# Sorted rows summed through two PSUM banks, layer 2 split over two chunks, and read-backs issued by ScalarE

## The chip, the cores and the metric

One core of one Trainium2 chip runs the whole program. The metric is the device time of one execution in microseconds, the median of several.

## The reference, cut to what matters

```python
# 6250 nodes of 256, 100000 edges; src is random, dst is sorted
h = relu(layernorm(x))
hn = h @ node_w + node_b
env = 0.5 * (cos(d * pi / 10) + 1) * (d < 10)
r = exp(-0.5 * ((d[:, None] - centers) / (abs(widths) + 1e-5)) ** 2) * env[:, None]   # 64 wide
r = silu(r @ rbf_w1 + rbf_b1) @ rbf_w2 + rbf_b2
W = silu(r @ filt_w1 + filt_b1)
W = silu(W @ filt_w2 + filt_b2) @ filt_w3 + filt_b3                                    # 256 wide
msg = hn[dst] * W
agg = segment_sum(msg, src)                                                            # by node
g = h + agg
out = (g - mean(g)) / sqrt(var(g) + 1e-5) * ln_g + ln_b
return x + out * sigmoid(out @ gate_w + gate_b)
```

## The kernel before, in words

Five engines run one program each, tied by semaphores that are counted. The order on every engine is written out, and each engine, its DMA issues too, works strictly in that order.

**Start.** Ten groups of 640 nodes go through layer norm, ReLU and the product with node_w; the results go to a table in HBM (hn_tab). DVE counts how many edges of each of three spans fall in each block of 128 nodes (`count`, one instruction for a block); from this `tables` works out where each block's messages will lie in HBM (by_node). Rows of by_node that nothing will fill are zeroed, 49 of the transfers by GpSimd's queue (L544 to L546, from 105.4 us on, the last at 167.1 us; the gathers start at 168.0 us), and the distances of superchunks 2 and 3 are issued by SP's queue from 130.9 to 135.9 us.

**Edge loop.** An edge is in a tile of 128, a tile in a chunk of 512, a chunk in a superchunk of 1024; there are 196 chunks and 98 superchunks. `edge_loop` takes one chunk a step and four steps a turn, the first two turns written out, the rest as hardware loops. In step t each engine works on three chunks at once: layer 2 of t (L817; weights of two layers are folded into it), layer 3 of t-1 (L833), and the last layer of t-2 (L850). Layers 2 and 3 have two PSUM banks each (z2, z3) for the two halves of the 256 outputs, layer 1 has z1, the last layer wps. After each layer ScalarE writes SiLU twice, as float32 and rounded (L677, L678, L689, L690), and DVE subtracts the two into a remainder (`rest`, L1132), so that three products with rounded halves stand for a float32 product (`TERMS`). DVE multiplies the last layer's output by the gathered rows of hn_tab (L1148) and works out each edge's rank in its block (`targets`, L1083 to L1094). GpSimd gathers eight tiles a superchunk (L552) and scatters the messages of the superchunk before last to by_node (L564), in turn.

**Sums.** From turn 26 on (`PH_IT`) the loop also sums the rows that lie in by_node, eight quads (of four tiles) a turn: SP's queue reads a quad back (L461, `loads`) after it has waited for the sums of the quad four earlier (L465), DVE makes a 0/1 mask from the rows' node numbers (`picks`, L1108), PE multiplies mask by rows (`sums`, L797) two tiles at a time into the bank cps, and DVE adds each tile's result to the running sums (`add`, L1119), at an address which it loads from a table (L1116). PE waits for the two adds before it fills cps again. Four such halves of quads stand in a step, at fixed places between the layers. `two` is SP's work in a turn for distances and indices, and `loads` follows it in SP's queue. The rows of the third span can be read only after all scatters; its 64 quads are summed after the loop (L862 and L1199), with the banks z2 and z3 in turn. The last ten groups then get the final layer norm and the gate.

## Time and the profile before

| what | us |
|---|---|
| median of 3 runs (3557.23 to 3562.0) | 3559.93 |
| profiled execution | 3554.14 |
| its span, first to last instruction | 3552.5 |
| start, to the third superchunk of GpSimd | 189.9 |
| edge loop without sums, till PE's branch into turn 26 | 1283.6 |
| turns 26 to 36 of the edge loop | 1283.6 to 2066.4 |
| turns 37 to 47 | 2066.4 to 2898.8 |
| turn 48, end of the pipeline, last scatters (96.8) | 2898.8 to 2995.6 |
| last 64 quads summed | 2995.6 to 3433 |
| final layer norm and gate (119.5) | 3433 to 3552.5 |

Over the span PE is busy 2620.7 us (74%), DVE 1967.2 (55%), GpSimd 1680.2 (47%), ScalarE 1411.5 (40%). The table's edges are the loops' branches or first matmuls of a stage. Engines are PE (TensorE; PEld loads its weights), DVE (VectorE), ACT (ScalarE), POOL (GpSimd) and SP (SyncE); a name with q is the engine's instruction queue. "L797" is a line of the kernel. PEclk is the granted clock of TensorE as a share of 2.4 GHz.

### The profile page before, as it was taken

To read this page: it belongs to the slowest core of one execution; us is meant where nothing else is said; L and a number is where in the kernel's file an instruction comes from. 1 tells how busy PE (TensorE), PEld (TensorE's weight loads), DVE (VectorE), ACT (ScalarE), POOL (GpSimd) and SP (SyncE) were. 2 spreads that over 40 slices of the span, in tenths; PEclk is the share of its full clock that TensorE was granted. 3 is DMA by queue.
4 is the path that set the end of the run, shared out by engine and by line. 5 is a ranking of instruction groups with operands and counts; after the bars stand their busy time and mean duration, and the time that the engine had idled before them with its cause. 6 is when DMAs were issued, how large, how long until landed. Compare 5 with 4: busy or idle time off the path is not lost.

```text
span 3552.5 us, 52087 instructions
## 1 busy us (share of the span) xinstructions
PE 2620.7 (74%) x11926; PEld 1980.0 (56%) x11926; DVE 1967.2 (55%) x4839; ACT 1411.5 (40%) x2232; POOL 1680.2 (47%) x1628
## 2 busy tenths in 40 slices
PE   4759888888888878887778776777777775555556
PEld 3547666666666656665666555555555564333335
DVE  7377555555555556655565655555555553333358
ACT  3638666666666643344434333343333331000002
POOL 0366777777777775354444534434433543000000
PEclk9779999999999988998999998898888897555568
DMA  7545555555433344444443444334334433222213
GB/s 226 178 113 164 173 169 161 164 166 166 132 121 121 123 157 161 128 135 148 133 140 127 160 126 133 121 114 143 129 121 126 128 105 120 79 79 79 79 59 120
DMA packets 339042, 473.23 MB, mean 133 GB/s; under 512 B 68289, under 2 KB 261729, under 8 KB 338946
## 3 DMA queue, kind: packets, MB, share of 16 engines
q1 hardware_dynamic: 247602, 243.20, 23.0%
q0 software_dynamic: 77616, 215.46, 18.3%
q10 hardware_dynamic: 13728, 13.67, 1.2%
q14 instruction: 81, 0.66, 0.1%
q8 instruction: 15, 0.25, 0.0%
HBM read 304.68 MB, written 167.47 MB: 133 GB/s over the span
## 4 chain that ended last, share of the span: by engine, by line
POOL 20%; issue 19%; PE 18%; DVE 16%; DVEq 15%; DMA 4%; SPq 1%; POOLq 1%; ACT 0%; ACTq 0%
DVEq L1116 12%; POOL by_node L564 11%; POOL work L552 10%; PE cps L797 6%; DMA x_sb<-by_node 4%; DVE agg L1119 3%; DVE pick_all L1108 3%; PE z3a L833 3%; DVE a_p L1132 2%; PE z3b L833 2%; PE z2a L797 2%; PE z L790 2%; PE z3a L797 2%; DVEq L1119 1%; DVE seen L1089 1%
## 5 line engine op out<-in xcount | busy, mean ns | idle before, releaser
L552 POOL DMA_INDIRECT work<-hn_tab,dst_c x784 | 815.6, 1040 | 714.8 <-DMA dst_c<-dst_cols 463.0
L564 POOL DMA_INDIRECT by_node<-work,target x784 | 836.3, 1067 | 451.0 <-issue 436.8
L797 PE MATMUL cps<-x_sb,pick_all 128*128 128x256 f32 x1472 | 458.8, 439 | 395.0 <-DVE agg L1119 210.7
L1119 DVE TENSOR_TENSOR agg<-agg,cps 128x256 f32 x736 | 309.1, 420 | 639.0 <-PE cps L797 377.3
L797 PEld LDWEIGHTS cps<-x_sb,pick_all 128*128 128x128 f32 x1472 | 277.2, 207 | 516.2 <-DVE agg L1119 374.8
L1132 DVE TENSOR_TENSOR a_p<-stage,a_p 128x512 fp32r<-128x512 f32 x784 | 507.9, 686 | 54.5 <-ACT a_p L678 28.4
L677 ACT ACTIVATE stage<-z2a,b_sb 128x512 f32<-128x512 f32 x196 | 134.4, 686 | 808.5 <-PE z2a L817 777.1
L833 PE MATMUL z3a<-a_p,f_p 128*128 128x512 f32 x1176 | 447.5, 526 | 0.0
L850 PE MATMUL wb<-f_p,a_p 128*128 128x256 f32 x2352 | 363.1, 302 | 0.0
L850 PE MATMUL wa<-f_p,a_p 128*128 128x256 f32 x2352 | 360.6, 300 | 0.0
L833 PEld LDWEIGHTS z3a<-a_p,f_p 128*128 128x128 f32 x1176 | 275.3, 239 | 144.2 <-issue 83.9
L850 PEld LDWEIGHTS wb<-f_p,a_p 128*128 128x128 f32 x2352 | 320.0, 198 | 10.8
L850 PEld LDWEIGHTS wa<-f_p,a_p 128*128 128x128 f32 x2352 | 319.0, 198 | 12.4 <-issue 2.8
L833 PE MATMUL z3b<-a_p,f_p 128*128 128x512 f32 x1176 | 317.0, 407 | 0.0
L1146 DVE TENSOR_SCALAR work<-src_c 128x2 int32<-128x2 int32 x392 | 70.4, 180 | 422.5 <-DMA by_node<-work,target 363.2
L833 PEld LDWEIGHTS z3b<-a_p,f_p 128*128 128x128 f32 x1176 | 238.9, 203 | 57.4
L689 ACT ACTIVATE stage<-z3a,fb_sb 128x512 f32<-128x512 f32 x196 | 137.1, 699 | 237.4 <-PE z3a L833 230.3
L1108 DVE TENSOR_TENSOR pick_all<-x_sb,iota_f 128x512 f32<-128x512 int32 x248 | 164.8, 687 | 95.1 <-DMA x_sb<-by_node 93.8
L817 PE MATMUL z2a<-a_p,w_p 64*128 64x512 f32 x588 | 200.4, 449 | 19.9 <-DVE a_p L1124 19.4
L607 ACT ACTIVATE work<-z 128x512 f32<-128x512 f32 x20 | 12.0, 599 | 506.9 <-PE z2b L737 505.4
L847 PE MATMUL wb<-bias_parts,ones_bf 96*128 96x256 bf16 x392 | 112.9, 288 | 111.0 <-DVE work L1148 111.0
L817 PE MATMUL z2b<-a_p,w_p 64*128 64x512 f32 x588 | 178.0, 411 | 0.0
(173 smaller groups left out, 3724.4 us busy)
## 6 DMA issues: line engine op xcount, KB each, us to landing
x_sb<-by_node SPq DMA_DIRECT2D x248, 528.0 KB, 3.9
work<-dist SPq DMA_DIRECT2D x196, 128.0 KB
work<-env_d SPq DMA_DIRECT2D x196, 128.0 KB
by_node<-zeros SPq DMA_DIRECT2D x16, 1056.0 KB, 6.9
by_node<-zeros SPq DMA_DIRECT2D x98, 132.0 KB
x_sb<-x SPq DMA_DIRECT2D x20, 640.0 KB, 5.2
work<-hn_tab,dst_c POOLq DMA_INDIRECT x784
by_node<-work,target POOLq DMA_INDIRECT x784, 2.5
```

What stands on the lines that cost most here:

```text
L552: pool.indirect_dma_start(out=hn_g[q][j // 2][:, (j % 2) * HID:(j % 2 + 1) * HID], out_offset=None, in_=hn_tab, in_offset=bass.IndirectOff ...
L564: pool.indirect_dma_start(out=by_node, out_offset=bass.IndirectOffsetOnAxis(ap=target[q][:, j:j + 1], axis=0), in_=mrow[q][:, j, :], in_of ...
L677: act.activation(a2[m], z2[m][:], ACT.Silu, bias=b23_sb[:, m:m + 1])
L689: act.activation(a3[m], z3[m][:], ACT.Silu, bias=fb2_sb[:, m:m + 1])
L797: i = nc.tensor.matmul(bank[:, e * HID:(e + 1) * HID], pick[slot][:, 2 * half + e, :], ph[slot][:, 2 * half + e, 0:HID], start=True, stop= ...
L817: i = nc.tensor.matmul(z2[m][:], w23_p[wi][part, m * P:(m + 1) * P], a1_p[q][ai][part, :], start=term == 0, stop=term == 2)
L833: i = nc.tensor.matmul(z3[m][:], f2_p[wi][:, kk, m * P:(m + 1) * P], a2_p[c1][ai][:, kk, :], start=kk + term == 0, stop=kk + term == 3)
L850: i = nc.tensor.matmul(o, a3_p[c2][ai][:, kk, tile * P:(tile + 1) * P], f3_p[wi][:, kk, :], start=False, stop=kk + term == 3)
L1108: V.tensor_tensor(pick[slot], ph[slot][:, :, HID:HID + 1].bitcast(I32).to_broadcast([P, 4, P]), again(iota_f[:], 4, P), ALU.is_equal).then ...
L1116: at = ve.value_load(win_row[0:1, bass.ds(tile, 1)], min_val=0, max_val=NB * HID)
L1119: V.tensor_tensor(node, node, bank[:, e * HID:(e + 1) * HID], ALU.add).then_inc(add_ready, 1)
L1132: V.tensor_tensor(a_p[k % 2][1][:, m, :], a[m], a_p[k % 2][0][:, m, :].bitcast(F32), ALU.subtract).then_inc(done, 1)
```

## The change

The sums go through two banks, cps and z1, two tiles in each; a tile is waited for and added by itself, and DVE's eight adds of a step stand between its other work. PE may be four tiles ahead of the adds in the loop and eight after it. Layer 1 writes to z2[0]. In step t layer 2 does the first half of chunk t and the second half of chunk t-1, term by term in turn, each with semaphores of its own; layer 3 begins with the half that is ready. The last layer's two halves stand at the start and the end of a step, and so do their products, the second a step later. Read-backs in the loop are issued by ScalarE's queue, two at the end of each step, each after a wait for the sums of its ring slot. The 49 zero fills move from GpSimd's queue to SP's, ahead of the distances of superchunks 2 and 3; SP fetches distances and the first index list a turn earlier. Five turns are written out in place of two, and the counts of spans 1 and 2, till now in one piece after step 7, are spread over steps 8 to 19. The spans change from 23/14/12 turns to 24/14/11, so 60 quads are left for after the loop; there the masks are made two quads ahead.

```diff
-ENDS = (23, 37, N_SUPER // 2)
+ENDS = (24, 38, N_SUPER // 2)
-QUADS = (112, 72, 64)
+QUADS = (112, 72, 60)
+UNROLLED = 5
+AHEAD = 8
+        sum_bank = [cps, z1]
...
-            for t in range(8):
+            for t in range(4 * UNROLLED):
...
+            sp.wait_ge(tab_v, 2)
+            sp.wait_ge(zero_fix, 16 * 8)
+            for b in range(NB):
+                first = sp.value_load(zero_a[0:1, b:b + 1], min_val=0, max_val=(N_TILES + 3 * NB - 1) * P)
+                sp.dma_start(by_node[bass.ds(first, P), :], zeros[:]).then_inc(zero_var, 16)
...
+                if j % 4 == 0:
+                    pool.wait_ge(rcol_ready, s * 2 + j // 4 + 1)
...
+            def reload(n, i):
+                act.wait_ge(seg_ready, 4 * (quad(n, i) + 1))
+                act.dma_start(ph[i % RING], quad_v[quad(n, i + RING)]).then_inc(ph_in[i % RING], 16)
...
+                if ph_on and (not isinstance(t, int) or k < 2):
+                    for i in range(2 * k, 2 * k + 2):
+                        reload(n, i)
...
+            def sums(tile, i, slot, bank, half, behind):
+                if i == 0:
+                    pe.wait_ge(pick_ready, tile[0] + 1)
+                pe.wait_ge(add_ready, tile[1] - i % 2 - behind + 2 + AHEAD)
+                nc.tensor.matmul(bank[:, half * HID:(half + 1) * HID], pick[slot][:, i, :], ph[slot][:, i, 0:HID],
+                                 start=True, stop=True).then_inc(seg_ready, 1)
...
+                for term, (wi, ai) in enumerate(TERMS):
+                    for m, (c, kc, done) in enumerate(((t, k, z2a_ready), (t - 1, (k + 3) % 4, z2b_ready))):
+                        if exists(c):
+                            part = slice(kc % 2 * R, kc % 2 * R + R)
+                            i = nc.tensor.matmul(z2[m][:], w23_p[wi][part, m * P:(m + 1) * P], a1_p[kc // 2][ai][part, :],
                                                  start=term == 0, stop=term == 2)
+                some_sums(range(0, 2))
...
+                weights_of(0)
+                some_sums(range(2, 4))
...
+                some_sums(range(4, 8))
+                weights_of(1)
...
+            def add(tile, bank, half):
+
+                at = ve.value_load(win_row[0:1, bass.ds(tile, 1)], min_val=0, max_val=NB * HID)
+                node = agg[:, bass.ds(at, HID)]
+                ve.wait_ge(seg_ready, tile - half + 2)
+                ve.wait_ge(add_ready, tile + AHEAD)
+                V.tensor_tensor(node, node, bank[:, half * HID:(half + 1) * HID], ALU.add).then_inc(add_ready, 1)
...
+                def sum_of(i):
+                    if ph_on:
+                        add(quad(n, 2 * k + i // 4) * 4 + i % 4, sum_bank[i % 4 // 2], i % 2)
...
+                if exists(t - 3):
+                    product(t - 3, n, k - 3, 1)
+                if exists(t):
+                    rest2(t, k, 0, a2a_ready, lo2a_ready)
+                if exists(t - 1):
+                    rest2(t - 1, k + 1, 1, a2b_ready, lo2b_ready)
+                sum_of(0)
+                if exists(t - 2):
+                    product(t - 2, n, k - 2, 0)
+                sum_of(1)
...
+                sum_of(2)
                 if k % 2 == 1:
                     s = n * 2 + k // 2
                     if exists(s, N_SUPER):
                         targets(s, n, k // 2)
...
+                sum_of(3)
+                if exists(t - 1):
+                    rest3(t - 1, k + 1, 0)
+                    sum_of(4)
+                    rest3(t - 1, k + 1, 1)
+                    sum_of(5)
+                if ph_on and (exists(t + 1) or k < 3):
+                    picks(quad(n, 2 * k + 2), 2 * k + 2, use(n, 2 * k + 2))
+                    sum_of(6)
+                    picks(quad(n, 2 * k + 3), 2 * k + 3, use(n, 2 * k + 3))
+                    sum_of(7)
...
+            def last_sums(it, more):
                 for i in range(RING):
                     q = it * RING + Q_FIRST[2] + i
+                    for e in range(4):
+                        if e == 2 and (more or i + 2 < RING):
+                            picks(q + 2, (i + 2) % RING, it + (Q_FIRST[2] + i + 2) // RING)
+                        j = (4 * i + e) % 8
+                        add(q * 4 + e, (z2 + z3)[j // 2], j % 2)
```

## Rows read from the trace of the kernel before

**Rows 1.** Busy time of the engines in stretches of the span.
```profile
core 0: us, PE busy (x) PEld busy (x) DVE busy (x) ACT busy (x) POOL busy (x), PEclk, DMA share, GB/s
...
316.00:1283.60 967.60, 818.69 (x4207) 626.03 (x4206) 545.51 (x1205) 600.08 (x942) 752.46 (x707) 0.93 0.48 153
1283.60:2066.40 782.80, 616.63 (x2804) 466.90 (x2803) 464.95 (x1053) 304.30 (x467) 393.23 (x375) 0.90 0.44 140
2066.40:2898.80 832.40, 615.61 (x2756) 470.64 (x2755) 453.80 (x1022) 299.75 (x458) 363.41 (x351) 0.87 0.40 127
...
2995.60:3433.00 437.40, 227.98 (x512) 151.01 (x512) 146.96 (x319) 0.00 (x0) 0.00 (x0) 0.57 0.26 76
```
**Rows 2.** Waits from 1283.6 to 2066.4 us: total, times, longest.
```profile
POOL work L552 <- DMA dst_c<-dst_cols: 226.5, 11, 22.7
DVE agg L1119 <- PE cps L797: 179.8, 109, 3.5
...
DVE agg L1119 <- DVE agg L1119: 75.5, 166, 0.7
...
DVE pick_all L1108 <- DMA x_sb<-by_node: 34.5, 22, 2.3
...
PEld z3a L833 <- issue: 18.2, 44, 0.5
PEld z2a L817 <- issue: 14.6, 44, 0.3
```
**Rows 3.** Chain of work from 2519 to 2527 us, its long pieces.
```profile
2520.39 3.25 issue
2523.84 2.24 issue
```
**Rows 4.** Waits from 2066.4 to 2898.8 us.
```profile
DVE agg L1119 <- issue: 79.3, 32, 7.9
```
**Rows 5.** Instructions in order of time, one quad of the last stage.
```profile
3151.72 0.42 DVE L1119 TENSOR_TENSOR agg<-agg,z2b 128x256 f32 x1 [0.56 <-DVE agg L1119]
3152.63 0.42 DVE L1119 TENSOR_TENSOR agg<-agg,z2b 128x256 f32 x1 [0.48 <-DVE agg L1119]
3152.97 0.68 DVE L1108 TENSOR_TENSOR pick_all<-x_sb,iota_f 128x512 f32<-128x512 int32 x1
...
3153.78 2.07 PE L797 MATMUL z3a<-x_sb,pick_all 128*128 128x256 f32 x4 [3.21 <-DVE pick_all L1108]
```
**Rows 6.** PE's instructions in one step with sums at the full clock.
```profile
2947.09 0.94 PE L850 MATMUL wb<-f_p,a_p 128*128 128x256 f32 x6
2948.61 1.10 PE L797 MATMUL cps<-x_sb,pick_all 128*128 128x256 f32 x4 [0.58 <-DVE agg L1119]
2949.64 0.97 PE L817 MATMUL z2a<-a_p,w_p 64*128 64x512 f32 x3
2950.45 0.86 PE L817 MATMUL z2b<-a_p,w_p 64*128 64x512 f32 x3
...
2953.08 1.74 PE L833 MATMUL z3a<-a_p,f_p 128*128 128x512 f32 x6
2954.66 1.53 PE L833 MATMUL z3b<-a_p,f_p 128*128 128x512 f32 x6
```
**Rows 7.** The line that issues read-backs, durations in ns; time to landing.
```profile
L461 SPq DMA_DIRECT2D x_sb<-by_node x248: 372/373/850, 1271.3 to 3403.8; - x124
...
DMA to landing us min/median/max: 3.4/3.9/8.4
```
**Rows 8.** SP's like zero fills in the loop; GpSimd's first gather and scatter.
```profile
703.97 16.40 SPq L492 DMA_DIRECT2D by_node<-zeros  x14
...
167.99 1.01 POOL L552 DMA_INDIRECT work<-hn_tab,dst_c  x1 [0.37 <-issue]
...
191.39 1.00 POOL L564 DMA_INDIRECT by_node<-work,target  x1 [0.31 <-issue]
```
**Rows 9.** GpSimd around DVE's counts.
```profile
273.14 0.98 POOL L552 DMA_INDIRECT work<-hn_tab,dst_c  x1 [18.56 <-DVE work L1148]
282.15 1.29 POOL L564 DMA_INDIRECT by_node<-work,target  x1 [8.04 <-issue]
```

More of the change, by code:

```diff
@@ L471, in landed, with two @@
                         sp.wait_ge(scat[q][pair], 32 * (supers // 2))
+            def two(n, more=True, dist_more=True):
+                src_of(n * 2, 0)
+                dst_of(n * 2 + 1, n, 1)
+                src_of(n * 2 + 1, 1)
+                if more:
+                    dst_of(n * 2 + 2, n + 1, 0)
+                if dist_more:
+                    for q in range(2):
+                        distances(n * 2 + 4 + q, q)
             for s in range(2, 4):
+                distances(s, s % 2)
+            dst_of(2, 1, 0)
+            for s in range(4, 6):
                 distances(s, s % 2)
@@ L789, in layer1 @@
                     pe.wait_ge(hT_ready, N_GROUPS)
-                nc.tensor.matmul(z1[:], w1_sb[:], r_in[q][:], start=True, stop=True).then_inc(z1_ready, 1)
-            def sums(q, slot, half, bank, free):
-                pe.wait_ge(pick_ready, q + 1)
-                pe.wait_ge(add_ready, free)
-                for e in range(2):
-                    i = nc.tensor.matmul(bank[:, e * HID:(e + 1) * HID], pick[slot][:, 2 * half + e, :],
-                                         ph[slot][:, 2 * half + e, 0:HID], start=True, stop=True)
-                i.then_inc(seg_ready, 1)
+                wait_past(pe, a2a_ready, s * 2)
@@ L820, in step @@
-                half(0)
+                        for i in which:
+                            q = quad(n, 2 * k + i // 4)
+                            sums((q, q * 4 + i % 4), i % 4, (2 * k + i // 4) % RING, sum_bank[i % 4 // 2], i % 2, 4)
+                if exists(t) and k % 2 == 0:
+                    pe.wait_ge(a1_ready, n * 2 + k // 2 + 1)
+                    pe.wait_ge(lo1_ready, n * 2 + k // 2 + 1)
+                if exists(t):
+                    wait_past(pe, a2a_ready, t)
+                if exists(t - 1):
+                    wait_past(pe, a2b_ready, t - 1)
@@ new lines, in step, with weights_of @@
+                some_sums(range(0, 2))
+                c2 = k % 2
+                def weights_of(pair):
+                    if not exists(t - 2):
+                        return
+                    if pair == 0:
+                        pe.wait_ge(a3_ready, t * 2 - 2)
+                        pe.wait_ge(lo3_ready, t * 2 - 2)
+                    wait_past(pe, msg_ready, t * 2 - 5 + pair)
+                    for i2 in range(2):
+                        tile = pair * 2 + i2
+                        o = wps[pair][:, i2 * HID:(i2 + 1) * HID]
+                        nc.tensor.matmul(o, ones_bf[:], bias_parts[:, 0, :], start=True, stop=False)
+                        for kk in range(2):
+                            for term, (ai, wi) in enumerate(TERMS):
+                                i = nc.tensor.matmul(o, a3_p[c2][ai][:, kk, tile * P:(tile + 1) * P], f3_p[wi][:, kk, :],
+                                                     start=False, stop=kk + term == 3)
+                    i.then_inc(w_ready, 1)
@@ L941, in rest_of_tables @@
             def rest_of_tables():
-                ve.wait_ge(cnt_step, 4 * 8 + 1)
-                for g in (1, 2):
-                    count(g, range(NB))
                 tables(1, (1, 2))
@@ L1137, in messages, with product @@
+            def product(c, n, k, pair):
                 s_half = k % 2
@@ L1172, in step @@
                         basis(n * 2 + 2 + i, i)
-                if exists(t - 1):
-                    rest(t - 1, k + 1, a3_ready, a3, a3_p, w_ready, lo3_ready)
-                if exists(t - 2):
-                    messages(t - 2, n, k - 2, lambda: half(2))
-                else:
-                    half(2)
-                half(3)
-                if ph_on and (exists(t + 1) or k < 3):
-                    for i in range(2):
-                        picks(quad(n, 2 * k + 2 + i), 2 * k + 2 + i, use(n, 2 * k + 2 + i))
+                sum_of(2)
                 if k % 2 == 1:
```

226 lines of the change are left out of this document (95 added, 131 removed).

## The prediction

> **What bounds the kernel now.** I read the stages first [rows 1]. From 316 to 1283.6 us the edge loop runs without sums; from 1283.6 to 2898.8 (its turns 26 to 47) it also sums sorted rows; from 2995.6 to 3433 only sums are left. The edges of the stages are the loops' own branch instructions.
>
> Without sums GpSimd sets the pace: busy 752.46 of 967.6 us, and ahead of each of its 707 instructions stand 0.30 us of issue, 212 us together. That is all of it.
>
> With sums no engine is full. DVE is busy 464.95 us in turns 26 to 36, 42.3 a turn, and PE 616.63, 56.1 a turn, where a turn lasts 71.2 us. The waits say why [rows 2]: DVE waits 179.8 us, 16.3 a turn, for a matmul into cps, 6.9 between two adds and 3.1 for rows to land. PE in turn waits for DVE's adds. One PSUM bank goes to and fro, four tiles a step in pairs, and neither engine can run ahead. Turns 37 to 47 last 75.7 us, 4.5 more, with the same work. The chain of work shows 3.25 and 2.24 us of "issue" around a branch of DVE's queue [rows 3], and the waits 79.3 us of it in these turns [rows 4]. This is the fetch of code after a branch: no releaser, once a turn, at one place.
>
> In the last stage a quad (four tiles) takes 437.4/64 = 6.83 us. Its rows [rows 5] show a relay: two adds 0.91 us apart, 0.34 to the mask ("pick"), 0.81 to the first matmul, 2.07 for one pair at the lower clock, and then the adds again. The mask of the next quad is made only after the last add of this one, so PE is never ahead.
>
> **The change, part by part.**
>
> *Last stage.* Masks are made two quads ahead, PE may run eight tiles ahead of the adds, and 60 quads are left for 64. DVE alone then counts. An add follows an add by 0.91 us, of which 0.42 is the add; the rest is the register load of its address and the waits, and these stay. With the wait for the sum at every tile it is 0.98 (0.56 idle in place of 0.48 [rows 5]). A quad is two add intervals and the one over the quad's edge at 0.98, 0.34 to the mask and 0.95 from the mask to the next add: 4.23 us. PE needs 4.14 for the quad at 1.2 GHz and 2.3 at 2.4, so it is just covered. 60 x 4.25 + 8 to fill = 263 us for 437.4: 174 less. Bounds: 4.0 a quad (waits hidden), and 5.0 if PE at 1.2 GHz and DVE hold each other up by turns: 248 to 308 us.
>
> *Loop with sums.* Two banks (z1 is free since layer 1 goes into z2a), each tile its own step, and the adds are strewn between DVE's other work. What a turn must hold:
> PE, from one step at 2.4 GHz [rows 6]: layer 2 1.7, four pairs of sums at 1.10 4.4, layer 3 3.1, the last layer 3.4 (four times 0.84, what a tile adds), and layer 1 (1.0) in odd steps: 12.6 and 13.6 a step, 52.4 a turn. Measured are 56.1 at a clock of 0.90, a factor of 1.07.
> DVE: 42.3 busy and some 0.3 us for each of 32 address loads that other work does not hide: 52.
> GpSimd: 32 instructions and their issue, 44 us. ScalarE: 27.7, and what moves to it, below.
> Nothing reaches 71; what is left is the order. The longest way round goes through odd steps. From the end of layer 2: two activations 1.4, the second half and its remainder to 3.3, add 0.9, product 0.7, add 0.9, remainder of layer 1 0.6, add 0.9, the ranks of the edges 3.1, add 0.9: 11.3. Only then may PE sum the last pair (1.1), do the second half of the last layer (1.7) and layer 2 again (1.7): 15.8. Even steps have no ranks and are PE's, 12.6. With the factor 1.07 on PE's parts 16.1 and 13.5, 59.2 a turn; PE's issue ahead of layers 2 and 3 adds (18.2 + 14.6)/11 = 3.0 [rows 2], and 32 single waits of 0.05 us add 1.6. I take 64 us.
> The fetch stall stays where the code falls badly. The same body had none in turns 26 to 36 and had it in 37 to 47, so I expect it in one of the two loops, half of it covered by PE's new lead: 1.6 us a turn on average. Together 65.6 x 22 = 1443 us for 1615.2: 172 less. Bounds: PE's own 56.1 plus 3.0, 59 a turn, 1298; and 73.4, no gain.
>
> The Trainium skill (Runtime: NRT & Kernel Launch, Instruction fetch mechanics) says that an engine holds two blocks of 256 instructions and that a taken branch out of that window waits for a fetch. A turn of DVE's loop issues some 355 instructions, by my count of the queue's rows, and a few dozen more after the change; such a body lies in two blocks or in three, which fits a stall in one loop and none in the other. By the rule a longer body falls into three blocks more often, so both loops could stall: that is the first rival below.
>
> *Transfers.* 184 read-backs leave SP's queue for ScalarE's, two at the end of each step. One costs 0.37 us of queue and lands after 3.9 [rows 7]. With its register work and the wait I count 1.2 us a step on ScalarE, behind its last activation. ScalarE waits there until the step's last sum is done, and next needs layer 2 of the next step, which PE finishes 1.7 + 1.7 us later: hidden. If two issues took over 3.4 us, every step would grow by the rest. The rows are wanted as masks a step later, some 14 us, against 8.4 at the most to land: the 3.1 us a turn of waiting for rows goes (inside the 64). What was behind these waits in SP's queue, the indices of the gathers, comes earlier: GpSimd's idle 226.5 us for dst_c [rows 2] vanish, and bring nothing, since it has over 25 us a turn to spare.
>
> *Zero fills.* 49 transfers leave GpSimd's queue for SP's. SP's like ones cost 16.40/14 = 1.17 us each [rows 8], so 57 us, and behind them in the queue stand the distances of superchunks 2 and 3. These are needed by ScalarE in step 0, and are issued till about 173 in place of 136 us; with some 5 us to land ScalarE, and all behind it, waits 40 us. GpSimd can gather from about 130 in place of 168, but its first scatter needs the ranks and messages of superchunk 0, four steps of the fill after 178, which I put at 209 in place of 191 [rows 8]: 18 later.
>
> *Counts.* The 98 counts that stopped DVE for 30 us, and GpSimd for 18.56 + 8.04 [rows 9], are spread over steps 8 to 19, three us a step. GpSimd's step there is 11, DVE's work 6.2 + 3.1: hidden. 26.6 less. With the 18 of the zero fills 9 less in all. If the cover failed in those twelve steps, it would cost some 15 us.
>
> Layer 2 split over two steps, the low-order bits in one instruction for four tiles, and the wait for them on GpSimd's queue: a gain of at most 0.1 us of DVE and a cost of at most 0.1 us of GpSimd per superchunk, 5 us over the loop; counted at nothing. The steps between the loop and the last stage (96.8 us) and the last 119.5 stay.
>
> **Sum.** 174 + 172 + 9 = 355 off the profiled execution's 3554.1: 3199. The median of the runs lies 5.8 above that execution, so 3205.
>
> **Rivals.**
> 1. The fetch stall stays in both loops and is not covered, and the way round is as long as the odd step at the lower clock: 64 + 5.5 = 69.5 a turn, 1529. For it: every add, mask and remainder waits behind DVE's queue, as it did in turns 37 to 47 (4.5 in full). Against: PE may now be a bank ahead. 3205 + 86 = 3291. Chance 0.24.
> 2. The ranks do not hold PE up and the loop is PE's: 59 a turn, 1298. For it: the clock was 0.93 where PE was densest [rows 1]. Against: at most four tiles of lead. 3205 - 145 = 3060. Chance 0.2.
> 3. Slower. ScalarE's queue is now in the ring: its two waits for sums at the end of a step come before the activations of the next. If an issue there took so long that every one of the 88 steps grew, the change would lose once a turn lasts (1615.2 + 183)/22 = 81.7 us, 4.4 us a step above my 16.1 + 13.5 and extras, so issues of some 3.9 us each. The longest issue on SP was 0.85 [rows 7]. At 5 us each a step grows by 6.6, 580 us in all less the 355 and the time is about 3790. Chance 0.03.
> 4. The last stage keeps its relay because PE stays at 1.2 GHz, where four tiles need 4.14 us: up to 5.0 a quad, 45 more. It goes with any of the others; inside the range.
>
> My forecast's chance is 0.5, with a range of its own of 3140 to 3270 (a turn of 63 to 68 us), and 0.03 is left for what I did not see. The range of all reaches to rival 2 below, 3060, half of which lies under it, and above to rival 1 with rival 4, 3345: some 0.18 is left out. A difference of 0.2%, 7 us, is about what a measurement here can tell from no change; only rival 3 and a loop without gain together with a failed last stage end near or beyond it: faster 0.95, same 0.01, slower 0.04.
>
> **What would show it.** In the last stage, DVE's adds 0.9 to 1.0 us apart without a wait for PE, 4.2 us a quad. In the loop, turns of 64 us, waits of PE for DVE's adds only in odd steps behind the ranks, ScalarE's issues of 0.4 us, GpSimd never idle for dst_c. At the start, ScalarE idle till about 178 for the distances, the first scatter near 209, and no gap of GpSimd near 260. Wrong I would be if the turns stay at 70 or more, with "issue" in both loops of DVE, if masks wait for rows, or if ScalarE's queue shows long issues.

## The result and the profile after

The changed kernel takes 3005.18 us, the median of four runs (3002.51 to 3012.18), for 3559.05 before (3557.23 to 3562.0, four runs): a ratio of 0.8446, 95% interval 0.8431 to 0.8462. It is 554 us faster where 355 were forecast, and lies 55 us below the range. The profiled execution took 3012.18 us with a span of 3010.4, so the spans differ by 542.1 us.

First the stages again, the view of [rows 1] for the changed kernel. The sums now start at 1261.9 us (turn 26), the loop's last branch is at 2559.3, and the last stage runs from 2648 to 2891.

```profile
core 0: us, PE busy (x) PEld busy (x) DVE busy (x) ACT busy (x) POOL busy (x), PEclk, DMA share, GB/s
...
316.00:1261.90 945.90, 748.42 (x4153) 588.74 (x4152) 554.89 (x1215) 591.77 (x924) 731.49 (x701) 0.90 0.48 153
1261.90:1969.80 707.90, 599.27 (x3039) 470.15 (x3038) 512.18 (x1095) 326.61 (x508) 423.45 (x402) 0.91 0.57 171
1969.80:2559.30 589.50, 491.13 (x2508) 382.36 (x2508) 416.58 (x895) 270.11 (x420) 336.28 (x320) 0.93 0.54 163
...
2648.00:2891.00 243.00, 160.71 (x477) 99.64 (x475) 136.28 (x300) 0.00 (x0) 0.00 (x0) 0.84 0.45 131
```

Against before: up to turn 26 21.7 us less, the 22 turns with sums 1297.4 for 1615.2, so 317.8 less, the steps between the loop and the last stage 88.7 for 96.8, 8.1 less, and the last stage 243.0 for 437.4, 194.4 less. Together that is 542.0, all of the difference.

A turn with sums takes 58.97 us in the mean of all 22. The edge at 1969.8 is one of DVE's queue, the others are PE's; by PE's own branches (its queue's rows, the last one of the loop at 2559.3) the turns are not equal:

```profile
L379 PEldq COMPARE_BRANCH  x1: 221/221/221, 1332.9 to 1332.9; - x1
L379 PEldq COMPARE_BRANCH  x1: 215/215/215, 1965.9 to 1965.9; - x1
```

Turn 26 takes 71.0 us, as PE waits 10.1 us once for the first mask. Turns 27 to 37 take 57.5 each and turns 38 to 47 59.3, so 1.8 more. Read in the same way, the kernel before took 69.6 in turns 27 to 37 and 77.1 in turns 38 to 47 (PE's branches at 1362.3, 2127.7 and 2898.8), so its two loops lay 7.5 us a turn apart and not 4.5.

The waits of the 22 turns (total, times, longest) answer to [rows 2]:

```profile
POOL by_node L567 <- DVE target L1185: 307.9, 41, 12.2
...
PE z L818 <- DVE agg L1146: 182.5, 86, 3.5
...
DVE a_p L1151 <- ACT a_p L672: 34.6, 44, 0.8
...
DVE agg L1146 <- PE z L818: 29.6, 100, 0.8
...
DVE agg L1146 <- PE cps L818: 12.4, 23, 0.9
...
DVE pick_all L1137 <- DMA x_sb<-by_node: 8.3, 2, 6.4
```

DVE waited 16.3 us a turn for PE before and waits 1.9 now ((29.6 + 12.4)/22). PE still waits for DVE, and almost only at one of its two banks: z, whose adds stand around the ranks. GpSimd no longer waits for indices. It waits for the ranks ("target"), with time to spare.

PE's rows show where in a step that wait is. The four steps of one turn, each from one start of layer 2 (L839) to the next, are an odd one of 16.38 us, an even one of 11.33, an odd one of 17.12 and an even one of 13.21, 58.04 together; the first two are shown more fully:

```profile
1666.20 0.49 PE L839 MATMUL z2a<-a_p,w_p 64*128 64x512 f32 x1
1666.21 0.50 PE L839 MATMUL z2b<-a_p,w_p 64*128 64x512 f32 x1
...
1667.10 1.13 PE L818 MATMUL cps<-x_sb,pick_all 128*128 128x256 f32 x4
...
1670.59 1.02 PE L811 MATMUL z2a<-work,w_sb 128*128 128x512 f32 x2
...
1678.44 2.07 PE L818 MATMUL z<-x_sb,pick_all 128*128 128x256 f32 x4 [3.17 <-DVE agg L1146]
...
1682.58 0.50 PE L839 MATMUL z2a<-a_p,w_p 64*128 64x512 f32 x1
...
1683.48 1.13 PE L818 MATMUL cps<-x_sb,pick_all 128*128 128x256 f32 x4
1684.44 0.28 PE L856 MATMUL wa<-bias_parts,ones_bf 96*128 96x256 bf16 x1
...
1686.11 1.02 PE L818 MATMUL z<-x_sb,pick_all 128*128 128x256 f32 x4
1686.79 1.04 PE L878 MATMUL z3a<-a_p,f_p 128*128 128x512 f32 x3
...
1689.76 1.03 PE L818 MATMUL cps<-x_sb,pick_all 128*128 128x256 f32 x4
1691.17 1.13 PE L818 MATMUL z<-x_sb,pick_all 128*128 128x256 f32 x4 [0.39 <-DVE agg L1146]
1692.14 0.28 PE L856 MATMUL wb<-bias_parts,ones_bf 96*128 96x256 bf16 x1
...
1693.91 0.50 PE L839 MATMUL z2a<-a_p,w_p 64*128 64x512 f32 x1
...
1706.01 2.07 PE L818 MATMUL z<-x_sb,pick_all 128*128 128x256 f32 x4 [3.03 <-DVE agg L1146]
...
1711.03 0.79 PE L839 MATMUL z2a<-a_p,w_p 64*128 64x512 f32 x1
...
1724.24 0.50 PE L839 MATMUL z2a<-a_p,w_p 64*128 64x512 f32 x1
```

Two things are to be seen. The matmuls of layer 2 come in pairs that start 0.01 us apart, so that the next work starts 0.90 us after the first of the six; [rows 6] had them one after another, 0.97 and 0.86. And behind the wait of 3.17 us the two sums take 2.07 us in place of 1.13: PE had stood idle, and the rows after it are those of 1.2 GHz. From there to layer 2 it is 4.14 us, where the same work takes 2.74 in the even step (1691.17 to 1693.91); in the other odd step it is 5.02 (1706.01 to 1711.03).

The longer even step, from 1711.03 on, is not set by PE's work alone. ScalarE has to load a table before its first activation behind layer 2:

```profile
1712.65 1.28 ACT L688 ACT_TABLE_LOAD   x1 [6.05 <-PE z2a L839]
```

DVE's remainder waits for that activation (3.44 us in all, till 1715.34), and PE waits 0.19 and 1.31 us for two of the adds behind it.

DVE's rows of the same odd step name what PE waited for:

```profile
1673.19 0.69 DVE L1151 TENSOR_TENSOR a_p<-stage,a_p 128x512 fp32r<-128x512 f32 x1 [0.80 <-ACT a_p L672]
1674.42 0.42 DVE L1146 TENSOR_TENSOR agg<-agg,z 128x256 f32 x1 [0.54 <-issue]
1674.76 0.16 DVE L1112 TENSOR_SCALAR which<-src_c 128x8 int32<-128x8 int32 x1
...
1677.57 0.20 DVE L1123 TENSOR_TENSOR run<-run,seen 128x49 f32<-128x49 f32 x1
1677.96 0.42 DVE L1146 TENSOR_TENSOR agg<-agg,z 128x256 f32 x1 [0.19 <-issue]
```

The ranks (L1112 to L1123) stand between two adds out of the bank z. The second ends at 1678.38, 11.28 us after layer 2 gave way to the first sums (1667.10), where the forecast had 11.3, and PE starts 0.06 us later. But DVE had stood idle on the way: at 1673.19 it had waited 0.80 us for ScalarE's activation of layer 1, which PE's layer 1 (L811, 1670.59) releases, and the waits above have this 44 times, once in each odd step.

In the last stage [rows 5], DVE's rows are now close together (a mask, then adds):

```profile
2723.54 0.68 DVE L1137 TENSOR_TENSOR pick_all<-x_sb,iota_f 128x512 f32<-128x512 int32 x1
2724.31 0.42 DVE L1146 TENSOR_TENSOR agg<-agg,z2b 128x256 f32 x1
2725.24 0.42 DVE L1146 TENSOR_TENSOR agg<-agg,z2b 128x256 f32 x1 [0.51 <-PE z2a L818]
2726.27 0.42 DVE L1146 TENSOR_TENSOR agg<-agg,z3a 128x256 f32 x1 [0.61 <-DVE agg L1146]
...
2728.23 0.42 DVE L1146 TENSOR_TENSOR agg<-agg,z3b 128x256 f32 x1
...
2730.70 0.42 DVE L1146 TENSOR_TENSOR agg<-agg,z2a 128x256 f32 x1 [1.00 <-PE z3a L818]
```

An add follows an add by 0.93 or 1.03 us, and a quad takes 3.92 (2724.31 to 2728.23); where PE falls to 1.2 GHz, as in the row with 1.00 us of idle, it is 4.5. The mean is 243.0/60 = 4.05.

At the start ScalarE waits 35.74 us for the distances, till 171.88 us. GpSimd's first gather is at 128.40, and this is its first scatter [rows 8]:

```profile
205.44 1.00 POOL L567 DMA_INDIRECT by_node<-work,target  x1 [12.09 <-DVE work L1180]
```

### The profile page after: what moved, and what is told of

Same layout as the page of the kernel before. It is cut to its first block, busy times and chain, and to the rows that moved or that the text cites. A ratio compares the mean times of both kernels' runs of the same rounds, so it can differ in the third digit from the quotient of the medians.

```text
span 3010.4 us, 52963 instructions
## 1 busy us (share of the span) xinstructions
PE 2331.3 (77%) x11894; PEld 1800.4 (60%) x11894; DVE 1965.8 (65%) x4623; ACT 1405.1 (47%) x2232; POOL 1642.8 (55%) x1579
## 3 DMA queue, kind: packets, MB, share of 16 engines
q10 hardware_dynamic: 108768, 111.00, 12.8%
## 4 chain that ended last, share of the span: by engine, by line
PE 26%; POOL 21%; issue 19%; DVE 14%; DVEq 9%; ACT 3%; SPq 3%; DMA 3%; POOLq 1%; ACTq 0%
POOL by_node L567 11%; POOL work L553 10%; DVEq L1142 7%; PE z L818 6%; PE wb L859 5%; PE wa L859 4%; PE z2a L839 3%; DVE agg L1146 3%; PE cps L818 3%; PE z2a L811 2%; DMA by_node<-work,target 1%; DVE seen L1118 1%; DVE st L1011 1%; ACT a_p L672 1%; PE wb L856 1%
## 5 line engine op out<-in xcount | busy, mean ns | idle before, releaser
L878 PE MATMUL z3a<-a_p,f_p 128*128 128x512 f32 x1176 | 405.4, 455 | 20.3 <-DVE a_p L1157 20.3
L859 PE MATMUL wa<-f_p,a_p 128*128 128x256 f32 x2352 | 398.4, 320 | 0.0
L818 PE MATMUL z<-x_sb,pick_all 128*128 128x256 f32 x736 | 230.3, 441 | 187.2 <-DVE agg L1146 186.9
L878 PEld LDWEIGHTS z3a<-a_p,f_p 128*128 128x128 f32 x1176 | 230.3, 202 | 115.7 <-issue 57.9
L818 PEld LDWEIGHTS z<-x_sb,pick_all 128*128 128x128 f32 x736 | 141.9, 213 | 237.1 <-DVE agg L1146 222.2
L856 PE MATMUL wa<-bias_parts,ones_bf 96*128 96x256 bf16 x392 | 118.3, 302 | 169.9 <-DVE a_p L1164 145.4
L839 PE MATMUL z2a<-a_p,w_p 64*128 64x512 f32 x588 | 198.5, 446 | 34.6 <-DVE a_p L1151 33.1
L818 PE MATMUL cps<-x_sb,pick_all 128*128 128x256 f32 x736 | 202.5, 398 | 21.2 <-DVE agg L1146 11.2
L1146 DVE TENSOR_TENSOR agg<-agg,z 128x256 f32 x368 | 154.8, 421 | 83.7 <-issue 35.3
L1175 DVE TENSOR_SCALAR work<-src_c 128x4 int32<-128x4 int32 x196 | 47.5, 242 | 243.5 <-DMA by_node<-work,target 243.3
L1146 DVE TENSOR_TENSOR agg<-agg,cps 128x256 f32 x368 | 155.0, 421 | 70.9 <-issue 30.9
```

The source lines that it names most:

```text
L818: nc.tensor.matmul(bank[:, half * HID:(half + 1) * HID], pick[slot][:, i, :], ph[slot][:, i, 0:HID], start=True, stop=True).then_inc(seg_r ...
L839: i = nc.tensor.matmul(z2[m][:], w23_p[wi][part, m * P:(m + 1) * P], a1_p[kc // 2][ai][part, :], start=term == 0, stop=term == 2)
L856: nc.tensor.matmul(o, ones_bf[:], bias_parts[:, 0, :], start=True, stop=False)
L859: i = nc.tensor.matmul(o, a3_p[c2][ai][:, kk, tile * P:(tile + 1) * P], f3_p[wi][:, kk, :], start=False, stop=kk + term == 3)
L878: i = nc.tensor.matmul(z3[m][:], f2_p[wi][:, kk, m * P:(m + 1) * P], a2_p[c1][ai][:, kk, :], start=kk + term == 0, stop=kk + term == 3)
L1146: V.tensor_tensor(node, node, bank[:, half * HID:(half + 1) * HID], ALU.add).then_inc(add_ready, 1)
```

## The experiments

The theory after the result, A: a way round through DVE's ranks holds the odd steps, as forecast; the second bank and the lead of the masks carry the gain; and the loop beat the forecast because PE's share of a step was put too high. The rivals were that PE's side-by-side matmuls in layer 2 explain the miss, that the queue of the read-backs matters by itself, and that the stall of DVE's code fetch was behind the unequal turns.

**1. The ranks, one add later.** In odd steps the ranks (and the counts) stand behind the fourth add in place of ahead of it.

```
                 sum_of(2)
-                if k % 2 == 1: ... targets(s, n, k // 2)
-                sum_of(3)
+                sum_of(3)
+                if k % 2 == 1: ... targets(s, n, k // 2)
```

> The changed kernel, but in odd steps DVE works out the ranks after the fourth add and not ahead of it. The trace shows PE waiting 3.0 us in each odd step for the add that stands behind the ranks. Theory A (ring through the ranks): the odd steps lose these 3 us, until the next ring closes; a turn of 53 to 56 us in place of 59, -65 to -130 us. Rival B (PE's own work sets 59 us a turn, as the second rival of the prediction had it): within 10 us of the changed kernel.

2909.82 us (2904.73 to 2912.64), ratio 0.8166 (0.8144 to 0.8188), 95 less than the changed kernel. A turn takes 54.3 us ((2460.3 - 1264.9)/22). So a way round through the ranks is real and held the odd steps. PE's rows show what is late next, the mask for the first sums of the step after the ranks; the wait at z has shrunk from 3.17 us to 0.43:

```profile
1664.36 1.13 PE L818 MATMUL z<-x_sb,pick_all 128*128 128x256 f32 x4 [0.43 <-DVE agg L1146]
...
1669.93 1.13 PE L818 MATMUL cps<-x_sb,pick_all 128*128 128x256 f32 x4 [1.87 <-DVE pick_all L1137]
```

**2. The ranks between the two masks** at the end of the odd step, two adds behind them.

```
                     picks(quad(n, 2 * k + 2), ...)
+                    ranks()
                     sum_of(6)
```

> The changed kernel with the ranks of the edges moved further back than in the run with the ranks behind the fourth add: they now stand between the two masks at the end of the odd step, with two adds behind them. Theory A (the run before it was held up in odd steps by the mask that the next step's first sums wait for, 1.9 to 2.1 us, and by the half clock after it): a turn of 50 to 53 us in place of 54.3, total 2820 to 2880. Rival B (what is left is PE's own work, 47.8 us busy a turn, and the wait only moves to the second bank): within 15 us of 2910. Rival C (the adds behind the ranks hold up the second pair of the next step): above 2925.

2888.91 us (2884.43 to 2889.96), ratio 0.8099 (0.8079 to 0.8119). A turn takes 52.8 us in the mean, within A's bounds; the total is 9 above A's, since the stage without sums grew by 12.5 us (turn 26 is entered at 1274.4): there GpSimd sets the pace. Its waits for the ranks in that stage grew from 3.8 to 8.4 us only, so most of the 12.5 us stays open. The window of the 22 turns:

```profile
1274.40:2436.60 1162.20, 1026.87 (x5545) 800.38 (x5544) 912.88 (x1981) 597.20 (x928) 751.97 (x719) 0.99 0.61 186
```

The same 5545 matmuls kept PE busy for 1090.40 us in the changed kernel at a clock of 0.92 (the view of its 22 turns), and for 1026.87 here at 0.99. PE is thus busy 63.5 us less, beside the 135.2 us that the loop gained; the waits of 3 us are gone. That all of the 63.5 went into the loop's time is not shown, as PE does not hold every step.

What this run shows besides is what the fetch stall costs once the ranks are out of the way. PE's branches, with the entry at 1274.4 and the end at 2436.6 from the window:

```profile
L379 PEldq COMPARE_BRANCH  x1: 231/231/231, 1337.1 to 1337.1; - x1
L379 PEldq COMPARE_BRANCH  x1: 215/215/215, 1887.7 to 1887.7; - x1
```

Turns 27 to 37 take 50.1 us and turns 38 to 47 54.9. The gap behind DVE's branch (nothing runs on DVE, and no releaser is named) is 0.2 to 0.4 us in the first and 2.8 to 3.0 in the second, from the end of turn 38 on; turn 38 itself still takes 50.7. In experiment 1 it is 51.9 and 56.3. That the stall is the whole of this difference is not shown, but it comes with it.

**3. One bank.** Both pairs of sums go to cps, a sum two tiles behind its adds in place of four.

```
-        sum_bank = [cps, z1]
+        sum_bank = [cps, cps]
...
-                            sums(..., sum_bank[i % 4 // 2], i % 2, 4)
+                            sums(..., sum_bank[i % 4 // 2], i % 2, 2)
```

> The changed kernel with one PSUM bank for the sums in the loop (cps for all four pairs) and so PE at most two tiles ahead of the adds; single adds and their places stay. Theory A (the second bank and the lead it gives are what ended the waits of PE and DVE for each other): a pair of sums waits for adds that stand behind a product or a remainder, steps of 18 us in place of 14.7, +250 to +330 us. Rival C (it is the single adds strewn between other work that did it, the bank adds little): under +80 us.

3703.96 us (3699.09 to 3711.93), ratio 1.0402 (1.0373 to 1.0431): 699 more than with two banks, more than twice what A expected, and slower than the kernel before. A turn takes 89.3 us. PE's rows show pairs waiting, in their place in the queue, for two adds that DVE makes behind other work, and layer 3 and the last layer wait behind them; one of them:

```profile
1717.03 1.13 PE L818 MATMUL cps<-x_sb,pick_all 128*128 128x256 f32 x4 [3.21 <-DVE agg L1146]
```

The strewn adds are good with a lead of a bank and bad without one: the kernel before, with one bank and its adds in pairs, needed 73.4. So two banks are not a gain beside the new order; the order rests on them. The other half, two banks with the adds left in pairs, was not run, so how much the second bank would give by itself stays open.

**4. The masks of the last stage late.** A quad's mask is made right before its own adds, with the eight tiles of lead kept.

```
-                        if e == 2 and (more or i + 2 < RING):
-                            picks(q + 2, (i + 2) % RING, ...)
+                        if e == 0:
+                            picks(q, i, ...)
```

> The changed kernel, but after the loop the mask of a quad is made right before its own adds, not two quads ahead. Theory A (the relay mask, PE, add, mask was what cost 6.8 us a quad): back to 6.2 to 6.8 us a quad, +130 to +165 us on 60 quads. Rival D (PE's lead of eight tiles and single waits did it, the masks' place little): under +50 us.

3129.53 us (3125.67 to 3137.97), ratio 0.8791 (0.8765 to 0.8816): 124 more, a little under A's 130. The relay of [rows 5] is back, here with an idle of 2.42 us behind the mask:

```profile
2720.60 0.69 DVE L1137 TENSOR_TENSOR pick_all<-x_sb,iota_f 128x512 f32<-128x512 int32 x1
2723.71 0.42 DVE L1146 TENSOR_TENSOR agg<-agg,z3a 128x256 f32 x1 [2.42 <-PE z3a L818]
```

The stage takes 365.4 us, 6.09 a quad, at a clock of 0.64 for 0.84. Of its gain, 122 us are the early masks; the other 72 are four quads fewer (27 us at the old 6.83) and the lead of PE inside a quad.

**5. Layer 2, side by side or not.** Three runs. The first only changes the order of issue (the half outside, the term inside):

```
-                for term, (wi, ai) in enumerate(TERMS):
-                    for m, (c, kc, done) in enumerate(...):
+                for m, (c, kc, done) in enumerate(...):
+                    for term, (wi, ai) in enumerate(TERMS):
```

> The changed kernel, but layer 2 does the three terms of one half and then the three of the other, in place of term by term in turn. In the changed kernel's trace the two matmuls of a term, of two chunks whose inputs lie in different halves of the partitions, start within 0.01 us of each other, and all six take 0.96 us where before they took 1.67. Theory A (they truly run side by side, and layer 2 lies in the ring of PE and DVE in every step): each of the 92 steps with sums grows by 0.7 us, the loop without sums stays GpSimd's, so +55 to +70 us. Rival B (the overlap is in the records only, or the time hides in PE's waits for DVE): under +15 us.

3015.47 us (3007.43 to 3018.94), ratio 0.8462 (0.8442 to 0.8482), 22 turns of 1298.0 us in all, as in the changed kernel. It told nothing of the cost, because the pairs still start together (1670.35 and 1670.36).

The second takes the cause away: both halves read the same 64 partitions.

```
-                            part = slice(kc % 2 * R, kc % 2 * R + R)
+                            part = slice(k % 2 * R, k % 2 * R + R)
```

> The changed kernel, where the second half of layer 2 reads the same 64 partitions as the first half in place of the other 64 (so it multiplies the rows of another chunk; the last half of the features is then not the reference's). Number and size of all instructions stay. Theory A (two matmuls over different halves of the partitions run side by side, 0.96 us for six in place of 1.67, and each step with sums has layer 2 in its ring or is PE's): 0.7 us a step, 92 steps, +55 to +70 us over 3005, layer 2 takes 1.6 to 1.7 us in the trace. Rival B (the side-by-side run lies in slack): less than +15.

3038.71 us (3037.31 to 3046.5), ratio 0.8537 (0.8517 to 0.8558), 34 more than the changed kernel, which neither A nor B expected. Now the six run one after another:

```profile
1678.60 0.50 PE L839 MATMUL z2a<-a_p,w_p 64*128 64x512 f32 x1
1678.94 0.39 PE L839 MATMUL z2b<-a_p,w_p 64*128 64x512 f32 x1
...
1680.20 1.13 PE L818 MATMUL cps<-x_sb,pick_all 128*128 128x256 f32 x4
```

1.60 us to the next sum in place of 0.90. That is 0.70 x 88 = 62 us over the 22 turns, and the turns grew by 14.4 us only (1271.3 to 2583.1 us). The window shows where the rest went:

```profile
1271.30:2583.10 1311.80, 1119.11 (x5545) 878.06 (x5544) 930.51 (x1989) 596.77 (x928) 754.83 (x722) 0.95 0.56 165
```

PE is busy 28.7 us longer, not 62: a PE with less idle was granted 0.95 of its clock for 0.92, which gives half of it back; and its idle time fell from 207.0 to 192.7, another 14.3. In the trace a wait of 2.92 us (before 1691.30) and one of 3.03 (before 1718.65), at the place of the two long waits of the changed kernel, are followed by sums of 1.13 us and not of 2.07; why they are not is open. The third run keeps the rows and puts both halves of one chunk in a step again, as in the kernel before:

```
-  ... (t - 1, (k + 3) % 4, z2b_ready)
+  ... (t, k, z2b_ready)        (and so on ScalarE and DVE)
```

> The changed kernel with layer 2 of one chunk in a step again (both halves of the features, the same 64 partitions), everything else as changed. Theory A (all that the split of layer 2 over two chunks is worth is that its matmuls run side by side): +55 to +75 us, like the run that only changes the rows read. Rival B (the split also takes the second activation out of the way of layer 3): +110 or more. Rival C (the split is worth nothing): less than +15.

3034.8 us (3030.69 to 3046.29), ratio 0.8529 (0.8503 to 0.8555), 22 turns of 1315.4 us, the same within 4 us as with the same rows. So layer 2 over two chunks is worth what its side-by-side matmuls are worth: 14 to 18 us in the loop, a quarter of A's number. These are single executions, and those of the changed kernel differ by up to 10 us among themselves. The spans differ from the changed kernel's by 25.3 and 19.6 us (9.4 and 1.9 of it ahead of turn 26) and the medians by 34 and 30, since the changed kernel's profiled execution lay 7 us above its median.

**6. Who issues the read-backs.** In the changed kernel, SyncE's queue issues them again, spread between its other transfers:

```
             def two(n, more=True, dist_more=True, part=0):
                 src_of(n * 2, 0)
                 dst_of(n * 2 + 1, n, 1)
+                if part: reload(n, range(4))
                 src_of(n * 2 + 1, 1)
                 ...
+                if part > 4: reload(n, range(4, 8))
```

> The changed kernel with one thing undone: in the loop the 184 read-backs of sorted rows are issued by SyncE's queue again, spread between its other work. Theory A (the gain of the loop comes from the two banks and the order of the sums, the queue of the read-backs only takes away a wait of 3.1 us a turn that now lies in slack): within 15 us of the changed kernel's 3005. Rival (ScalarE's queue matters by itself, since SyncE's queue puts the rows behind its waits for gathers): masks wait for rows again and the turn grows by 3 us or more, 66 us or more over 22 turns, 3070 or above.

3003.94 us (2997.82 to 3010.4), ratio 0.8427 (0.8405 to 0.8449): no difference. And the kernel before with nothing but the read-backs moved to ScalarE's queue, two at the end of each step (the same `reload` as in the change, with seg_ready counted in pairs of sums):

> The kernel before, with only the read-backs moved to ScalarE's queue, two at the end of each step. Theory A: DVE's waits for landed rows (34.5 us in eleven turns, 3.1 a turn) go, GpSimd no longer idles for the indices, and the one bank keeps the turn above 69 us: between 3559 and 3490. Rival 1 (the queue carries the gain of the whole change): below 3400. Rival 2 (two waits for sums on ScalarE's queue, which in the kernel before come late in the step, hold up its activations): slower than 3559.

3465.3 us (3458.85 to 3480.77), ratio 0.9739 (0.9706 to 0.9773): 94 to 99 us less, above A's 70. In the waits of turns 26 to 36 none is left for landed rows ([rows 2] had 34.5 us of it), while those for PE stay (173.4 us for 179.8).

The 22 turns take 1528.0 us for 1615.2, 4.0 a turn less, of which 3.1 are the waits for rows. The rest goes with a clock of 0.92 for 0.89; I did not separate it. The same move is thus worth about 95 us in a kernel without lead and nothing in one with it, and there SyncE's queue does as well if it issues between its waits.

**7. The zero fills back on GpSimd's queue.**

```
-            for b in range(NB):  first = sp.value_load(...);   sp.dma_start(by_node[...], zeros[:])
+            for b in range(NB):  first = pool.value_load(...); pool.dma_start(by_node[...], zeros[:])
```

> The changed kernel with the 49 zero fills back on GpSimd's queue. Theory A (moving them put the distances of superchunks 2 and 3 some 37 us later and the first scatter 14 us later, 205 in place of 191, and GpSimd sets the pace from there on): the first scatter near 191 again, the loop with sums starts 10 to 18 us earlier, total 8 to 18 us below 3005. Rival (another queue or DVE holds the start, or GpSimd's earlier gathers pay for it): within 5 us of 3005.

2994.77 us (2984.73 to 2996.51), ratio 0.839 (0.8371 to 0.841), 10 less. Turn 26 starts 13.5 us earlier (1248.4), and the first scatter is back where [rows 8] had it, at 190.50.

So this part of the change is a loss of 10 to 14 us, as forecast (18), inside a change that gains.

**8. The code fetch.** In the kernel before, 128 waits that are already met are put into DVE's queue ahead of the edge loop, so that its code lies 128 instructions further.

```
             node_loop(ve, nodes, 0)
+            for _ in range(128):
+                ve.wait_ge(v_small, 1)
```

> The kernel before, with 128 waits that are already met put into DVE's queue ahead of the edge loop; they cost some us once, and all code of DVE behind them lies 128 instructions further. Theory A (the 4.5 us a turn by which turns 37 to 47 are longer than turns 26 to 36 is a fetch of code, which hangs on where the body lies): the two loops change, by 3 to 6 us a turn in one or both of them (turns 26 to 36 at 75 or more, or turns 37 to 47 at 72 or less), total moves by 35 us or more either way. Rival (it comes from the work or the transfers of these turns): 71.2 and 75.7 us a turn stay within 0.7, total within 15 us.

3569.67 us (3564.84 to 3579.66), ratio 1.0022 (1.001 to 1.0035). The total hardly moved, which is the rival's number, but the two loops did: by the edges of the table turns 26 to 36 take 74.4 us a turn in place of 71.2 (1283.1 to 2101.2), turns 37 to 47 73.4 in place of 75.7. By PE's branches (1363.1, 2165.1, 2909.0) turns 27 to 37 take 72.9 for 69.6 and turns 38 to 47 74.4 for 77.1. DVE's waits put down to issue are 58.1 us in the first loop, where the kernel before had 19.6, and 88.6 in the second, for 79.3 [rows 4]. Both loops have the stall now. DVE's first add behind the branch, in the first loop and in the second:

```profile
1668.55 0.42 DVE L1121 TENSOR_TENSOR agg<-agg,cps 128x256 f32 x1 [4.15 <-issue]
...
2251.61 0.42 DVE L1121 TENSOR_TENSOR agg<-agg,cps 128x256 f32 x1 [4.89 <-issue]
```

In the kernel before this idle is 0.66 us in the first loop (before 1581.48) and 6.51 in the second (before 2526.91). Nothing but the place of the code and 128 met waits ahead of the loop had changed, so the unequal turns hang on the place. The first loop changed by 3.2 us a turn and the second by 2.3, smaller than A's bounds of 75 and 72 asked for. The Trainium skill (Runtime: NRT & Kernel Launch, Instruction fetch mechanics) says that a taken branch out of the window held costs a fetch of its target, and this run agrees.

**9. The best version.** The ranks between the masks, and the zero fills on GpSimd's queue.

> The run with the ranks between the masks and, with it, the 49 zero fills back on GpSimd's queue. Theory A: the two gains lie in different stages and add up, 8 to 18 us below the run with the ranks between the masks. Rival: the second gives nothing once the first is in, within 5 us of it.

2864.21 us (2862.34 to 2868.49), ratio 0.8037 (0.8017 to 0.8057): 141 us faster than the changed kernel, 695 than the one before. The second edit brings 25 us here, more than the 10 alone and more than A's 18; turn 26 starts 24.1 us earlier (1250.3 for 1274.4), so all of it lies ahead of the loop with sums.

## Why the prediction was wrong, step by step

*What bounds the kernel before*: right. The one bank bound the loop with sums and the relay of the masks the last stage; experiments 3 and 4 bring each back. Only the difference between the two loops was read too small: 4.5 us a turn from edges of two queues, 7.5 by PE's own branches.

*Last stage*: right in its mechanism, 194.4 us for 174. DVE's own chain sets it, at 4.05 us a quad for 4.25. From a mask to the next add it is 0.68 to 0.77 us (2723.54 to 2724.31) where I had put 0.95, and the 8 us of filling are not there. Rival 4 came in a mild form: single pairs at 1.2 GHz lengthen a quad to 4.5.

*Loop with sums*: this step failed: 58.97 us a turn for 65.6, 146 of the 187 us by which the gain of the profiled executions was missed (542 for 355). The forecast was 59.2 for the steps, 4.8 on top for issue and single waits (with the rounding), and 1.6 for the fetch stall. Measured are 57.5 for a turn without the stall, so 1.7 less for the steps and nothing to be seen of the 4.8; the loop with the stall adds 0.8 a turn in the mean of all 22, for 1.6, and the long first turn 0.6, which was not counted.
- The terms on top were the larger error. A way round that is measured from start to start holds its engines' small waits and issues already.
- Even steps "are PE's, 12.6", 13.5 with the factor: 11.33 and 13.21 in the turn shown. In the first PE needs 0.90 for layer 2 (forecast 1.7), 3.63 for four pairs of sums (0.96 + 0.68 + 1.02 + 0.97, forecast 4.4), 2.97 for layer 3 (3.1), 3.44 for the last layer (3.4): 10.9 for 12.6. I had taken durations of rows where pipelined matmuls overlap, start to start is shorter, and I had taken layer 2 as serial. The second is longer by ScalarE's table load and the waits behind it, which the forecast did not have.
- Odd steps: 16.38 and 17.12 for 16.1. Ranks, waits of PE and their place came as forecast, but the path ahead of the ranks is another: not over the two activations and the second remainder of layer 2, but over PE's own work up to layer 1 (1667.10 to 1670.59) and ScalarE's activation of it, for which DVE waits. That its length is 11.28 us for 11.3 is in part luck: the remainder of layer 1 ends 1.49 us after the add before it, where 0.6 stood, and the four adds take 2.8 us of the way for 3.6.
- The factor 1.07 for a clock of 0.90 was spread over all PE's parts. In the trace the lower clock sits behind the waits in odd steps, where it adds 1.4 us (4.14 for 2.74) and 2.3 (5.02), and the even step shown first runs at 2.4 GHz throughout.
- The split of layer 2, counted at nothing, gave 14 to 18 us (experiment 5).
- The fetch stall did stay, as forecast, in one loop of the two. The chain shows 2.94 us of it at DVE's branch:

```profile
2028.45 2.94 issue
```

The gap is 2.8 to 3.1 us at each branch of DVE from the end of turn 38 on and 0.2 to 0.4 in turns 27 to 37, and the loop that has it takes 1.8 us a turn more (59.3 for 57.5). So about a third of it was covered, where the forecast had half. How much of the 1.8 is the stall stays open, as turn 38, ahead of the first gap, already takes 58.8. And it can cost more: with the ranks moved (experiments 1 and 2) the same gap goes with 4.4 and 4.8 us a turn.

On layer 2 the Trainium skill (TensorE: Matmul & The Clock Gate, Why this matters for your kernels) says that matmuls over few rows which sit at different groups of partitions run concurrently. The trace agrees, with starts 0.01 us apart. It was a rule that spoke on this change, and I left it out. By experiment 5 the side-by-side run is worth 14 to 18 us of the loop, where its 0.70 us a step would make 62.

Rival 2 gave the loop's number, 59 a turn and 1298 us, but not by its mechanism: it said that the ranks do not hold PE up, and experiment 1 shows that they do, by 4.6 us a turn. That its number was met is luck. Rival 1 (stall in both loops and uncovered) and rival 3 (ScalarE's queue in the ring) did not come. The issues on ScalarE's queue were short, 0.37 to 0.44 us:

```profile
L676 ACTq DMA_DIRECT2D x_sb<-by_node x180: 374/384/442, 1286.4 to 2587.3; - x180
```

*Transfers*: the waits for rows went, as forecast, and GpSimd's for indices too, without gain. That it lies inside the loop's number was right; experiments 5 and 6 add that it is no gain of the queue.

*Zero fills and counts*: 21.7 us for 9. Each step is there: 49 issues in 57.4 us, first gather at 128.40 (130), ScalarE idle for 35.7 us (40), first scatter at 205.44 (209), no gap near 260. Beyond that, some 15 us come from GpSimd's instructions, 731.49/701 = 1.043 us each in the stage without sums for 752.46/707 = 1.064, which I had not foreseen and can't explain. With 26.6 for the counts and a loss of 13.5 by experiment 7 for the zero fills this is 6 more than the 21.7 measured, and where these went is open too. The steps after the loop, counted at nothing, gave 8.1.

*The range* missed, but not by the loop: its lower end was rival 2, and that had the loop at 1298 us, for 1297.4 measured. The 55 us below it lie elsewhere: 20.4 in the last stage, 12.7 ahead of turn 26, 8.1 in the steps behind the loop, and 12.8 because the median of the runs was taken to lie 5.8 us above the profiled execution and lay 7.0 below. The lower end held all of these at the forecast's middle values. And 59 a turn was no lower bound of the loop either: it was made of PE's 56.1 busy us a turn, which held half-clock matmuls and a serial layer 2; the changed kernel's PE is busy 49.6 a turn (1090.40/22), and experiment 2's 46.7.

## What to carry to other kernels

Price PE's part of a step from start to start in a stretch at full clock, and put the lower clock only behind the waits where its rows show it: if the change removes the wait, the clock can come back too, and here PE was busy 63.5 us less in a loop that gained 135. When you have found the longest way round, its parts already hold the small waits of the engines on it, and they must not be added on top. Do not take a stall off that way for free either: here the loop with it took 1.8 us a turn more, and 4.8 more once the ranks had been moved. Take the turns of two loops between branches of one queue, and leave out the first turn; edges of two queues hid this difference. Look at every step of a turn: the shortest of the four does not stand for its kind. And a range whose ends move one stage only is too narrow: the other stages missed it by 55 us. Test each part of a redesign alone: the new order does not work without the second bank, the early masks carry the last stage, layer 2 gives some 15 us of the loop, the queue of the read-backs nothing, the moved zero fills lose 10, and the largest step left, the place of the ranks, was found by the same reading of PE's waits.

## What the runs showed of the hardware that I had not expected

- Matmuls over 64 rows that read different halves of the partitions and write different banks run at the same time, six of 512 columns within 0.90 us for 1.60. Issued one chain after the other, their pairs still started 0.01 us apart.
- In the changed kernel's turn shown, the waits of PE of 3.17 and 3.03 us were followed by 1.2 GHz for the next 3 and 6 us; in the run with the same rows (experiment 5) waits of 2.92 and 3.03 us were not. With such waits in two steps a turn, the granted clock of the loop was 0.92; in experiment 2, where PE's waits for adds are 1.6 us at the most, it was 0.99.
- Moving DVE's code by 128 instructions gave a loop without a stall behind its branch one of 3.7 to 4.3 us, and left one of 3.4 to 4.7 us in the other, whose turns still became 2.7 us shorter; the sum of both loops stayed nearly the same.
